# Rounding the feed-forward weights inside the first projection, and an earlier transpose of the negated maxima

### Which function is being tuned?

```python
x = layernorm(x + L0_attn(x))      # latent keys and values, rope, 16 heads, causal
x = layernorm(x + L0_ffn(x))
x = layernorm(x + L1_attn(x))
x = layernorm(x + L1_ffn(x))

def fp4_quant_dequant(x):          # blocks of 16 along the last dimension
    xb = x.reshape(shape[:-1] + (shape[-1] // 16, 16))
    scale = jnp.maximum(jnp.max(jnp.abs(xb), axis=-1, keepdims=True) / 6.0, 1e-12)
    xn = xb / scale
    idx = jnp.searchsorted(_MID, jnp.abs(xn))
    return (_GRID[idx] * jnp.sign(xn) * scale).reshape(shape)

def fp4_linear(x, w):
    return jnp.einsum('bsk,nk->bsn', fp4_quant_dequant(x), fp4_quant_dequant(w))

# L0_ffn, w_gate and w_up (704, 256), w_down (256, 704)
h = silu(fp4_linear(x, w_gate)) * fp4_linear(x, w_up)
y = fp4_linear(h, w_down)
```

### Which lines change?

The stage `mlp_weights` is gone. The first projection now loads the three matrices after its fourth block of tokens, into space that is the attention's output later. VectorE rounds them in ten pieces, eight of 512 columns and two of 704, two in each of the slots 0 to 4. Behind the last slot TensorE transposes them in 14 turns through the projection's ring of two banks, and ScalarE keeps five of them ahead of its last cast and nine behind it. The transposed weights are allotted before the projection. In attention the transpose of the negated maxima moves from behind the score of slot `gather_at + 5` to behind the values of slot `gather_at + 4`. `quantize` itself is moved and not altered.

```diff
+QUANT_STEPS = 10
...
+def quantize(dve, *lanes):
+    for q in lanes:
+        q.steps.ready()
+        q.steps.put(dve.tensor_reduce(q.amax, q.blocks(q.src), AX.X, ALU.max, apply_absolute_value=True))
+    for q in lanes:
+        q.steps.ready()
+        q.steps.put(dve.tensor_scalar(q.scale, q.amax, 1.0 / 6.0, 1e-12, ALU.mult, ALU.max))
+    for q in lanes:
+        q.steps.ready()
+        q.steps.put(dve.reciprocal(q.inv, q.scale))
+    for q in lanes:
+        q.steps.ready()
+        q.steps.put(dve.tensor_scalar(q.inv, q.inv, 1.0 - 2.0 ** -22, None, ALU.mult))
+    for q in lanes:
+        q.steps.ready()
+        q.steps.put(dve.tensor_tensor(q.blocks(q.norm), q.blocks(q.src), q.wide(q.inv), ALU.mult))
+    for q in lanes:
+        q.steps.ready()
+        q.steps.put(dve.tensor_scalar(q.step.bitcast(U32), q.norm.bitcast(U32), 0x7F800000, None, ALU.bitwise_and))
+    for q in lanes:
+        q.steps.ready()
+        q.steps.put(dve.tensor_scalar(q.step, q.step, 1.0, ROUND, ALU.max, ALU.mult))
+    for q in lanes:
+        q.steps.ready()
+        q.steps.put(dve.tensor_tensor(q.norm, q.norm, q.step, ALU.add))
+    for q in lanes:
+        q.steps.ready()
+        q.steps.put(dve.tensor_tensor(q.norm, q.norm, q.step, ALU.subtract))
+    for q in lanes:
+        q.steps.ready()
+        q.steps.put(dve.tensor_tensor(q.blocks(q.dst), q.blocks(q.norm), q.wide(q.scale), ALU.mult))
...
+WR = 88
+WA = FF // WR
+WCOLS = 2 * D
+ROUNDED = [(i, n) for i in range(2) for n in range(WA * D // WCOLS)] + [(2, n) for n in range(DC)]
+WEARLY = 5
+class Rounding:
+    def __init__(self, m, sb):
+        flat = m["space"][:].rearrange("p t d -> p (t d)")
+        GU = WA * D
+        self.w = m["w"]
+        self.gu = flat[0:WR, 0:2 * GU].rearrange("p (i n) -> p i n", i=2)
+        self.dn = flat[:, 2 * GU:2 * GU + DC * FF]
+        at = 2 * GU + DC * FF
+        self.norm, self.step = flat[:, at:at + FF], flat[:, at + FF:at + 2 * FF]
+        self.small = [sb("round_" + n, [P, FF // 16])[:] for n in ("amax", "scale", "inv")]
+        self.turns = []
+        for i in range(2):
+            for c in range(DC):
+                for a in range(0, WA, 4):
+                    self.turns.append((m["guT"][:, c, i * FF + a * WR:i * FF + (a + 4) * WR],
+                                       [(self.gu[:, i, (a + k) * D + c * P:(a + k) * D + (c + 1) * P], WR, P) for k in range(4)]))
+        for k in range(0, FF, P):
+            kw = min(P, FF - k)
+            self.turns.append((m["dT"][0:kw, k // P, :], [(self.dn[:, a * FF + k:a * FF + k + kw], P, kw) for a in range(DC)]))
+    def loads(self):
+        out = [(self.gu[:, i].rearrange("p (a d) -> p a d", a=WA), self.w[name].rearrange("(a p) d -> p a d", p=WR))
+               for i, name in enumerate(("w_gate", "w_up"))]
+        return out + [(self.dn.rearrange("p (a k) -> p a k", a=DC), self.w["w_down"].rearrange("(a p) k -> p a k", p=P))]
+    def piece(self, steps, n):
+        i, n = ROUNDED[n]
+        part = self.gu[:, i, n * WCOLS:(n + 1) * WCOLS] if i < 2 else self.dn[:, n * FF:(n + 1) * FF]
+        rows, cols = part.shape
+        bufs = [b[0:rows, 0:cols // 16] for b in self.small] + [b[0:rows, 0:cols] for b in (self.norm, self.step)]
+        return Quantized(steps, part, part, cols, bufs)
...
-def project_first(nc, core, ps, ident, x_dram, w, tables, q_parts, k_parts, v_dram, ones_to):
+def project_first(nc, core, ps, ident, x_dram, w, tables, q_parts, k_parts, v_dram, ones_to, mlp):
...
+        mlp_in = core.sem("proj0_mlp_in")
+        mlp_steps = core.sem("proj0_mlp_steps")
+        rounding = Rounding(mlp, sb)
...
+        turns += [("w", n, 0) for n in range(len(rounding.turns))]
...
                 load(3)
+                for dst, src in rounding.loads():
+                    sp.dma_start(dst, src).then_inc(mlp_in, 16)
...
+                def turn_weights():
+                    pe.wait_ge(mlp_steps, len(ROUNDED) * QUANT_STEPS)
+                    for n in range(len(rounding.turns)):
+                        dst = ring(number["w", n, 0])
+                        for m, (src, rows, cols) in enumerate(rounding.turns[n][1]):
+                            mm = pe.transpose(dst[0:cols, m * rows:(m + 1) * rows], src, ident[0:rows, 0:rows])
+                        mm.then_inc(s["turned"], 1)
...
                         rows_q(i + 1)
+                turn_weights()
...
+                    elif kind == "w":
+                        dst, items = rounding.turns[m]
+                        act.activation(dst, src[0:dst.shape[0], 0:len(items) * items[0][1]], ACT.Copy).then_inc(s["kept"], 1)
...
+                    if i == NB - 1:
+                        for n in range(WEARLY):
+                            keep(("w", n, 0))
                     if i >= 0:
                         cast("k", i)
+                for n in range(WEARLY, len(rounding.turns)):
+                    keep(("w", n, 0))
...
+                def round_piece(n):
+                    if 0 <= n < len(ROUNDED):
+                        if n == 0:
+                            dve.wait_ge(mlp_in, 48)
+                        steps = Chain(dve, mlp_steps, n, QUANT_STEPS)
+                        quantize(dve, rounding.piece(steps, n))
+                        steps.end()
...
+                    round_piece(2 * i)
                     if i >= 0:
                         leave("q", i)
+                    round_piece(2 * i + 1)
                 leave("k", NB - 1)
...
                             out.append(("gather",))
-                if slot == gather_at + 5:
-                    out.append(("turn_max",))
                 if slot == GH * LAG and u > 0:
                     out.append(("keep_out", u - 1))
                 if kt < LAG and h % 2 and u > 0:
@@ -978,6 +1112,8 @@
                     out.append(("values", u, kt - LAG, h // 2))
                 elif kt == LAG and h == GH - 1:
                     out += [("values", u, 0, part) for part in range(2)]
+                if slot == gather_at + 4:
+                    out.append(("turn_max",))
             if kt == LAG + 1 and u > 0:
...
-def mlp_weights(nc, core, ps, ident, w, wguT, wdT):
...
-                dve.wait_ge(w_in, 48)
-                steps = Chain(dve, steps_done, 0, 3 * QUANT_STEPS)
-                for i in range(2):
-                    quantize(dve, Quantized(steps, gu[:, i], gu[:, i], A * D, gub))
-                quantize(dve, Quantized(steps, dn[:], dn[:], DC * FF, dnb))
-                steps.end()
...
-                for n, (need, _, items) in enumerate(turns):
-                    pe.wait_ge(steps_done, need)
-                    if n >= 2:
-                        pe.wait_ge(kept, n - 1)
-                    for m, (src, rows, cols) in enumerate(items):
-                        mm = pe.transpose(ps[0:cols, n % 2, m * rows:(m + 1) * rows], src, ident[0:rows, 0:rows])
-                    mm.then_inc(turned, 1)
-            @block.scalar
-            def _(act):
-                for n, (_, dst, items) in enumerate(turns):
-                    act.wait_ge(turned, n + 1)
-                    act.activation(dst, ps[0:dst.shape[0], n % 2, 0:len(items) * items[0][1]], ACT.Copy).then_inc(kept, 1)
...
-        project_first(nc, core, ps, ident, x0, w0, (t["cos0"], t["sin0"]), q_parts, k_parts, v_dram, K)
-        core.clear()
-        attention(nc, core, ps, ident, 0, True, q_parts, k_parts, v_dram, K, a_all)
-        core.clear()
         with ExitStack() as own:
             wguT = sbuf(nc, own, "wguT", [P, DC, 2 * FF])
             wdT = sbuf(nc, own, "wdT", [P, -(-FF // P), D])
-            mlp_weights(nc, core, ps, ident, {"w_gate": t["L0_ffn_w_gate"], "w_up": t["L0_ffn_w_up"],
-                                              "w_down": t["L0_ffn_w_down"]}, wguT, wdT)
+            m = {"w": {"w_gate": t["L0_ffn_w_gate"], "w_up": t["L0_ffn_w_up"], "w_down": t["L0_ffn_w_down"]},
+                 "guT": wguT, "dT": wdT, "space": a_all}
+            project_first(nc, core, ps, ident, x0, w0, (t["cos0"], t["sin0"]), q_parts, k_parts, v_dram, K, m)
+            core.clear()
+            attention(nc, core, ps, ident, 0, True, q_parts, k_parts, v_dram, K, a_all)
             core.clear()
             mlp(nc, core, ps, ident, x0, t["L0_attn_W_o"], a_all, wguT, wdT)
             core.clear()
```

More of the change, by code:

```diff
@@ L143, in tok, with __init__, blocks, wide @@
     return bass.ds(j * n, n)
+QUANT_STEPS = 10
+class Quantized:
+    def __init__(self, steps, src, dst, n, bufs):
+        self.steps, self.src, self.dst = steps, src, dst
+        self.amax, self.scale, self.inv, self.norm, self.step = bufs
+        self.p, self.nb = src.shape[0], n // 16
+    def blocks(self, ap):
+        return ap.rearrange("p (b e) -> p b e", e=16)
+    def wide(self, ap):
+        return ap.unsqueeze(2).to_broadcast([self.p, self.nb, 16])
+def quantize(dve, *lanes):
[29 more added lines that the diff above has]
```

(28 more changed lines are left out.)

### What did one profiled run look like?

The page is one execution under the profiler, slowest core; times in us unless marked ns, Lnnn a source line. Parts: engine busy times, 40 slices in busy tenths (PEclk is TensorE's granted clock), DMA queues, the critical chain, the costliest instruction groups (busy, mean ns, idle before and its releaser), DMA issues. The chain is left out here.

```text
span 5256.2 us, 101772 instructions
## 1 busy us (share of the span) xinstructions
PE 4934.2 (94%) x42036; PEld 2008.4 (38%) x42036; DVE 4492.9 (85%) x5080; ACT 3774.7 (72%) x7189; POOL 311.8 (6%) x482
## 2 busy tenths in 40 slices
PE   7799999999999489878999999999999999999998
PEld 5333333433333255543333333333333333333343
DVE  5879889889876489759999999999999999999346
ACT  3378778787786322224888888888888888888853
POOL 5000000000000011130000000000000000000030
PEclk9699999999998699987999999999999999999999
DMA  6110010010000100060100001000010000000000
GB/s 205 39 43 8 11 43 11 8 43 11 11 7 8 25 12 13 22 209 15 43 8 5 5 5 43 8 5 5 17 31 8 5 5 8 8 4 5 9 1 32
DMA packets 138010, 131.30 MB, mean 25 GB/s; under 512 B 61579, under 2 KB 96267, under 8 KB 137547
## 3 DMA queue, kind: packets, MB, share of 16 engines
q1 hardware_dynamic: 137546, 124.80, 8.2%
HBM read 76.75 MB, written 46.66 MB: 23 GB/s over the span
## 5 line engine op out<-in xcount | busy, mean ns | idle before, releaser
L1273 DVE TENSOR_REDUCE att_mx<-ps 128x2 f32<-128x1024 f32 (+2 forms) x3200 | 3739.9, 1192 | 282.0 <-PE ps L1159 198.6
L1256 ACT ACTIVATE att_probs<-ps 128x512 f32<-128x512 f32 (+3 forms) x6400 | 3384.5, 583 | 609.0 <-PE ps L1197 298.4
L1222 PE MATMUL ps<-att_probs,att_V 128*17 128x256 f32 (+1 forms) x25088 | 1966.5, 388 | 0.3
L1197 PE MATMUL ps<-att_Q,K 50*128 50x512 f32 (+3 forms) x6400 | 1697.0, 495 | 42.4 <-ACT att_probs L1256 19.5
L1159 PE MATMUL ps<-K,att_Q 48*128 48x512 f32 (+2 forms) x6400 | 1396.4, 414 | 93.4 <-DVE att_mx L1273 54.6
L1197 PEld LDWEIGHTS ps<-att_Q,K 50*128 50x128 f32 x6400 | 660.8, 186 | 1403.5 <-ACT att_probs L1256 1274.7
L1222 PEld LDWEIGHTS ps<-att_probs,att_V 128*17 128x17 f32 x25088 | 425.5, 96 | 1061.1 <-issue 595.1
L1159 PEld LDWEIGHTS ps<-K,att_Q 48*128 48x128 f32 x6400 | 656.4, 194 | 175.4 <-DVE att_mx L1273 122.1
L1084 POOL TENSOR_SCALAR_AFFINE_SELECT att_probs<-att_probs 128x512 f32<-128x512 f32 x128 | 81.3, 635 | 1535.9 <-ACT att_probs L1256 1535.9
L1527 PE MATMUL ps<-wguT,mlp_xqT 128*128 128x512 f32 (+1 forms) x384 | 159.9, 567 | 0.5 <-DVE mlp_h L1635 0.2
L1726 POOL MEMSET mix_power<- 128x1 f32 x1 | 0.1, 98 | 2647.7 <-POOLq L131 2647.7
(11 more groups left out here) (221 smaller groups left out, 2328.5 us busy)
## 6 DMA issues: line engine op xcount, KB each, us to landing
att_Q<-qhi_scratch SPq DMA_DIRECT2D x256, 64.0 KB, 2.3
K<-khi_scratch SPq DMA_DIRECT2D x256, 64.0 KB, 2.3
v_scratch<-proj_vpad SPq DMA_DIRECT2D x16, 544.0 KB, 3.0
att_V<-v_scratch SPq DMA_DIRECT2D x64, 136.0 KB, 2.4
att_Q<-qlo_scratch SPq DMA_DIRECT2D x128, 64.0 KB, 2.3
K<-klo_scratch SPq DMA_DIRECT2D x128, 64.0 KB, 2.3
proj_x<-in_L_attn_x SPq DMA_DIRECT2D x8, 512.0 KB, 5.6
qhi_scratch<-proj_qhipart SPq DMA_DIRECT2D x16, 256.0 KB, 3.5
```

The lines of the kernel that those rows point to most:

```text
L1197: mm = pe.matmul(ring(at)[:, lo:QB], K[rows, par_of(u), j, kt * P:(kt + 1) * P], Q[rows, slot_of(u), j, lo:QB], start=True, stop=True)
L1222: mm = pe.matmul(ps[VW * h:VW * h + HV, 6, lo:(part + 1) * (QB // 2)], V[:, par_of(v), kt, HV * h:HV * (h + 1)], probs[:, (n_key[v] + kt) ...
L1256: act.activation(probs[:, (n_key[u] + kt) % PBUFS, column(h), lo:QB], ring(at)[:, lo:QB], ACT.Exp, scale=SCALE).then_inc(emptied, 1)
L1273: dve.tensor_reduce(mx[:, min(u % NQB, 1), :, j, qt, c], ps[:, 2 + 2 * pair:4 + 2 * pair, 0:max_width(u, i) // 2], AX.X, ALU.max).then_inc ...
```

### How fast was the old version?

| | |
|---|---|
| time, median of 3 runs | 5248.4 us (5246.89 to 5263.59) |
| the profiled execution's own time | 5257.91 us |
| its span | 5256.2 us |
| busy share PE, DVE, ACT, POOL | 94%, 85%, 72%, 6% |

### What did the forecast say?

It took the two changed stages as bounded by VectorE or plain latency. The terms -61.6 + 42 + 3 + 2 - 6 = -21 us gave 5228 us, plus 1 us for the clock 5229 us, between 5212 and 5244 us.

### Faster or slower?

Change in run time: -0.39%.

| | before | after |
|---|---|---|
| time, median of 20 runs | 5255.64 us | 5231.95 us |
| ratio | 1 | 0.9961, 95% interval 0.9948 to 0.9974 |
| profiled execution, time | 5257.91 us | 5224.03 us |
| its span | 5256.2 us | 5221.5 us |

By the ratio the change is worth 20.5 us (7 us either way at the interval's ends: 13.7 to 27.3). The two profiled executions differ by 34.7 us, which is more than the change is worth, so the stages are compared over several profiles further down.

What follows compares the result with a forecast made beforehand.

Steps and rivals of the forecast that it cites:

- The removed weight stage: Between attention and the next stage: removing the old weight stage, all but a barrier of about a microsecond, gives back 61.6 us.
- Ten pieces of rounding: In the first projection: four slots grow by 7.9 us and the fifth by 10.4 us, 42 us together.
- The wait for the weights' load: In the first projection, before the first piece of rounding: an estimated 3 us of waiting.
- The clock: Whole kernel: an allowance of 1 us on the summed time, 5228 us becoming 5229 us.
- The rival with TensorE at half speed throughout: First projection: TensorE's roughly 12 us a slot become 24, five slots grow by 12 us each; about 5246 us in all.
- The transposes at the end: At the end of the first projection: 2 us, most of the transposes hiding behind the last rotations and stores.
- The earlier transpose of the maxima: In attention: TensorE loses a wait for a free bank, the row reaches the queries a slot sooner; saves 6 us.

### Why the forecast met the time though four of its terms did not hold

The change made the kernel 20.5 us faster (ratio 0.9961, interval 0.9948 to 0.9974); 19.4 us were forecast. The main cause of the gain is the smaller part of the diff: with the transpose of the negated maxima moved and nothing else, the kernel ran at 0.9966, 17.8 us faster (interval 7 to 28). Moving the rounding netted 4.8 us in the profile of the changed kernel and 8.1 us in that of the kernel with the rounding alone moved (12 us by its ratio of 0.9977, interval 2.6 to 21.5). The parts measured singly add up to more than the whole, within their intervals.

- The removed weight stage was put at 61.6 us. It is gone, and from its first load (1753.5 us) to the next stage's (1815.2 us) it had taken 61.6 us. This held.
- Ten pieces of rounding, with the idle time of VectorE taken off, were put at 42 us: four slots that grow by 7.9 us, and one by 10.4. The three slots with narrow pieces and no other wait took 20.5 us for 12.1, the one with wide pieces 23.0; with the first slot less its wait for the weights (28.9 - 10.3 = 18.6 us for 12.0) the five grew by 42.7 us. This held. The old idle times of 1.27 and 1.52 us disappear, and a piece of 512 columns took the 5.3 us that were interpolated from 2048 and 256 columns (eight of these and two of 6.6 us are 55.6 us, not the 55.9 given, which changes nothing). What the sum left out is small: in each of the next three slots one rounding operation on 32 columns took 0.97 us instead of 0.18 while GpSimd worked on the products.
- The wait for the weights' load was put at 3 us and was 10.3 us. In a stage of their own the three loads had taken 14.4 us from the first issue to the first rounding (1753.5 to 1767.9 us). Here they took 23.4: they were asked for from 17.8 us on, the three issues behind the loads of tokens and tables lasted until 31 us, and the data came at 41.2. With the pieces one slot later the wait was gone and the stage 11.4 us shorter. This is the term that was mis-sized most in the first half of the sum.
- The clock was given 1 us and cost about 4. The rival with TensorE at half speed throughout would have brought 24-us slots, and did not come about: the slots with pieces stayed at 20.5 us though the granted clock averaged 0.84, because VectorE and not TensorE set their length. The cost came in a place that the forecast did not look at: behind the pieces, where TensorE sets the length again, two slots averaged a granted clock of 0.65 and 0.77, their eight query products took 5.61 and 4.69 us for 3.60, and the slots 14.5 and 14.6 us. That is 2.4 us more than the 12.1 and, against the 12.9 us of the last slot before, 1.7 us. With the rounding alone moved, another execution showed 13.6 and 12.1 us for these two slots, and products of 4.68 and 3.60 us.
- The transposes at the end were put at 2 us and cost nothing: from the last query product to the next stage it is 17.8 us before (109.33 to 127.1) and 17.7 after (166.29 to 183.94), and with the weights loaded and transposed but not rounded, the projection ended where it had before.
- The earlier transpose of the maxima was put at 6 us and measured at 17.8. The mechanism given was a wait for a free bank that goes, and a row that reaches the queries sooner. The second is real but small where the row moved by one slot (TensorE waits 16.4 us for it in all before, 14.6 with this part alone), and large where it moved the other way: with the transpose two slots later the kernel was 45 us slower. The first does not show: the gaps between TensorE's instructions sum to only about 0.2 us in a whole unit of the second attention, before and after alike. What the old place had against it is that it split a pair of scores. The stretch of five batches of values around the transpose took 6.78 or 6.79 us in every ordinary unit (4 heads, 512 queries) of the second attention where a pair is split. It took 6.52 to 6.56 us in every unit where none is split, be it with the transpose one slot earlier or one slot later than before. That is 0.23 us a unit, or 15 us for 64 units. Which resource the split pair holds up, the runs do not show. On average over five profiles with the transpose one slot earlier, against two with the old place, the second attention is 7.8 us shorter, which agrees with this, and the first 12.6 us, of which it explains 7.4; the rest was not separated.

So the rounding was forecast to net 13.6 us, the clock's 1 us taken off, and gave 5 to 8, and the transpose was forecast at 6 and gave about 15 to 20. The two misses cancel by luck, and that the gain came within 1.1 us of the forecast, and the time within 3 us (5231.95 for 5229), is owed to that. The kernel before itself ran at 5255.64 us in that comparison and not at the 5248.4 that the forecast started from.

The Trainium skill bears on the cost of the pieces: "VectorE: DVE Perf Modes", section "Mode 2×_2P — use both read ports for one tensor", says that fp32 `tensor_scalar` gets twice the rate there and fp32 `tensor_tensor` stays at the single rate. The trace agrees: on 512 columns the former took 0.42 us and the latter 0.69, on 2048 columns 1.22 and 2.29. Ten calls of the ten operations instead of three pay the fixed part of each operation ten times and not three: from 2048 to 512 columns a `tensor_tensor` falls to 0.30 of its time and not to 0.25.

### What carries over to other kernels?

Work that is moved into a stage costs what its engine has to do there beyond that engine's idle time in each slot; here the hidden part was 2.8 us of 10.7, and the stage removed was worth more than the rest only by a little, so look first for slots with more idle time, and start the work only in a slot where its data have landed. A short instruction put between two that belong together cost 0.23 us more here than ahead of them or behind them, once in every unit; count the units before calling it small, and look at what one slot earlier and one slot later would do. Where a single profile differs from another by more than the interval of the ratio, compare stages over several profiles, and compare a short stretch that repeats in every unit.

### What did the runs show of the hardware that was not expected?

- A DMA's issue on the SyncE queue is not a fixed cost. The three weight matrices, 704 KB each, took 0.32, 0.49 and 1.55 us to issue in a stage of their own, and 2.16, 5.29 and 5.71 us behind the loads of tokens and tables at the start of the first projection.
- TensorE's lower clock outlasts the idling that it follows: TensorE had idled 9.39 us, and the two slots without rounding behind that averaged a granted clock of 0.65 and 0.77.
- Small waits in the causal attention cost more than their length: 15 us more of waiting for the placed row came with a first attention 41 us longer and a granted clock of 0.91 for 0.97 in its middle. Behind one wait of 1.36 us the granted clock was 0.51 for 14 us with TensorE busy throughout.
- A transpose between two scores of a pair cost 0.23 us more than the same transpose ahead of or behind the pair (6.79 us for 6.56 over the same five batches).
- VectorE ran one operation on 32 columns in 0.97 us beside GpSimd's work on the products and in 0.18 us without it.
